# Attention with a linear branch: exponentials in two halves, the output bias ahead of the norms, and two VectorE steps moved

## The diff under test

Three things. The exponential of a slot is issued as two instructions of two heads each, each adding 1 to the semaphore that got 2 before; those who wait on that semaphore are unchanged. On GpSimd the bias of the output tile comes ahead of `rstd` and `rn` in a step. On VectorE the state additions of a block come at slot 14 of the step that computed them, not at slot 1 of the next, and the division of the linear branch's output comes in slot 6 ahead of the sum, not in slot 5 behind it.

```diff
@@ GpSimd
             for s in range(FIRST, LAST + 1):
                 n, t = prepared(s), norm_tile(s)
+                if out_tile(s) is not None:
+                    add_bias(out_tile(s))
                 if t is not None:
                     rstd_of(t)
                 if n is not None:
                     pool.wait_ge(ss_kept, n + 1)
                     pool.wait_ge(rns_done, n)
                     g_.tensor_tensor(rn[:], ss[:], minus_half[:], ALU.pow).then_inc(rn_done, 1)
-                if out_tile(s) is not None:
-                    add_bias(out_tile(s))
@@ ScalarE, exps
                 act.wait_ge(scored, i + 1)
-                s_.activation(prob[i % 3][:], ps[:, 0:HG, :], ACT.Exp, bias=-SHIFT, scale=inv_c[:, g:g + 1] if wide else 1.0 / CQK
-                              ).then_inc(exped, 2)
+                for p in range(2):
+                    if wide:
+                        s_.activation(prob[i % 3][:, 2 * p:2 * p + 2, :], ps[:, 2 * p:2 * p + 2, :], ACT.Exp, bias=-SHIFT,
+                                      scale=inv_c[:, g:g + 1]).then_inc(exped, 1)
+                    else:
+                        s_.activation(prob[i % 3][:, 2 * p:2 * p + 2, :], ps[:, 2 * p:2 * p + 2, :], ACT.Exp, bias=-SHIFT,
+                                      scale=1.0 / CQK).then_inc(exped, 1)
@@ VectorE, step
-                    if kt == 1 and p is not None:
-                        states(p)
...
                             keep_x(t, X0)
+                        if p is not None:
+                            divide_o(p)
...
                         mask(n, 0)
+                        states(n)
...
-                    if kt == 5 and p is not None:
-                        divide_o(p)
```

## What the kernel has to compute

```python
xn = _layernorm(x)
# linear branch, for every token t
S_kv = S_kv + einsum('bhd,bhe->bhde', kt, vt);  z = z + kt        # q, k = elu(.) + 1
out_t = einsum('bhd,bhde->bhe', qt, S_kv) / (einsum('bhd,bhd->bh', qt, z) + EPS)
# softmax branch
q_scaled = (q / norm(q) + query_embedding) * softplus(temperature)
attn = softmax(einsum('bhqd,bhkd->bhqk', q_scaled, k) / sqrt(hd))
h = einsum('bhqk,bhkd->bhqd', attn, v)
out = (h * masked_gates.sum(-1, keepdims=True)) @ Wp.T + bp
x = x + linear(xn) @ wo + out
```

## Baseline

| | before |
|---|---|
| median of three runs | 4108.06 us |
| the profiled execution, its span | 4108.06 us, 4106.2 us |
| TensorE busy | 3903.4 us (95%) |
| VectorE busy | 3425.3 us (83%) |
| ScalarE busy | 2754.2 us (67%) |
| GpSimd busy | 362.2 us (9%) |
| mean of one exponential, L903 | 1878 ns, x1024 |
| mean of one rstd, L690; of one rn, L729 | 605 ns; 2933 ns |
| GpSimd idle ahead of the bias, L704, until y landed | 474.8 us, 58 times |

### One profiled run, no edit

One profiled execution on the slowest core, in us unless ns is written; L12 is line 12 of the kernel. 1 busy time (PEld: TensorE's weight loads), 2 busy tenths in 40 slices (PEclk: granted clock), 3 DMA queues, 4 the chain that ended last, 5 costly groups with the idle time before them and its releaser, 6 DMA issues.

```text
span 4106.2 us, 87938 instructions
## 1 busy us (share of the span) xinstructions
PE 3903.4 (95%) x36031; PEld 1602.8 (39%) x36032; DVE 3425.3 (83%) x3532; ACT 2754.2 (67%) x2809; POOL 362.2 (9%) x229
## 2 busy tenths in 40 slices
PE   3889999999999999999999999999999999999999
PEld 1543333333334434444434434434433343443323
DVE  5668888888888888888888888889788788888887
ACT  2457777777776667677667676667666666666663
POOL 3100000000000000000000000100000000000121
PEclk8899999999999999999999999999999999999999
DMA  5322212221122223223222322323222221321223
GB/s 212 105 63 57 70 50 59 58 69 54 53 79 84 80 60 100 71 64 93 75 74 75 87 62 86 90 59 89 65 59 75 74 70 54 90 63 56 73 82 110
DMA packets 366538, 313.07 MB, mean 76 GB/s; under 512 B 159448, under 2 KB 314552, under 8 KB 365492
## 3 DMA queue, kind: packets, MB, share of 16 engines
q1 hardware_dynamic: 365412, 298.98, 24.8%
q10 hardware_dynamic: 720, 8.39, 0.5%
HBM read 231.26 MB, written 76.01 MB: 75 GB/s over the span
## 4 chain that ended last, share of the span: by engine, by line
PE 84%; ACT 10%; issue 2%; DVE 2%; SPq 1%; DMA 1%; ACTq 0%; POOL 0%; DVEq 0%; POOLq 0%
PE ps L1220 19%; PE ps L1206 19%; PE ps L1079 17%; ACT prob L903 9%; PE ps L1087 8%; PE ps L1176 8%; PE ps L1124 3%; PE ps L1104 2%; PE ps L1150 2%; PE ps L1132 2%; PE ps L1116 2%; PE ps L1145 1%; SPq L429 1%; PE ps L1187 0%; DVE acc L1751 0%
## 5 line engine op out<-in xcount | busy, mean ns | idle before, releaser
L903 ACT ACTIVATE prob<-ps 128x2048 f32<-128x2048 f32 x1024 | 1923.5, 1878 | 555.5 <-PE ps L1206 550.9
L1751 DVE TENSOR_TENSOR acc<-acc,prob 128x2048 f32<-128x2048 f32 x896 | 2079.6, 2321 | 103.6 <-ACT prob L903 87.5
L1220 PE MATMUL ps<-prob,v 128*32 128x512 f32 x8192 | 1091.0, 605 | 0.0
L1206 PE MATMUL ps<-q_hi,k_hi 32*128 32x512 f16 x4096 | 422.4, 384 | 97.4 <-ACT prob L903 97.4
L1206 PE MATMUL ps<-q_lo,k_hi 32*128 32x512 f16 x4096 | 411.6, 374 | 0.0
L1206 PE MATMUL ps<-q_hi,k_lo 32*128 32x512 f16 x4096 | 411.6, 374 | 0.0
L1079 PE MATMUL ps<-x_hi,w_hi 128*128 128x512 f16 x1024 | 393.9, 385 | 3.0 <-ACT rdl L856 2.3
L1079 PE MATMUL ps<-x_lo,w_hi 128*128 128x512 f16 x1024 | 391.8, 383 | 0.0
L1079 PE MATMUL ps<-x_hi,w_lo 128*128 128x512 f16 x1024 | 391.5, 382 | 0.0
L1176 PE MATMUL ps<-wop_hi,fin 128*128 128x512 f16 x1024 | 331.8, 382 | 3.9 <-DMA y<-in_x 2.2
L1220 PEld LDWEIGHTS ps<-prob,v 128*32 128x32 f32 x8192 | 161.1, 108 | 433.6 <-issue 433.6
(11 more groups left out here) (261 smaller groups left out, 4518.0 us busy)
## 6 DMA issues: line engine op xcount, KB each, us to landing
x_hi<-xhi_scratch SPq DMA_DIRECT2D x64, 512.0 KB, 6.6
x_lo<-xlo_scratch SPq DMA_DIRECT2D x64, 512.0 KB, 8.0
x_in<-in_x SPq DMA_DIRECT2D x64, 256.0 KB, 7.5
rq<-rq_scratch SPq DMA_DIRECT2D x64, 256.0 KB
rdl<-rdl_scratch SPq DMA_DIRECT2D x64, 256.0 KB
y<-in_x SPq DMA_DIRECT2D x64, 256.0 KB, 6.1
out<-y SPq DMA_DIRECT2D x64, 256.0 KB, 5.9
rden<-rden_scratch SPq DMA_DIRECT2D x63, 256.0 KB
```

The costliest lines, as they stand in the source:

```text
L903: s_.activation(prob[i % 3][:], ps[:, 0:HG, :], ACT.Exp, bias=-SHIFT, scale=inv_c[:, g:g + 1] if wide else 1.0 / CQK).then_inc(exped, 2)
L1206: last = t_.matmul(bank[h], kk[rows32(h), cols128(kt)], qq[rows32(h), :], start=(kk is kh and qq is qh), stop=(kk is kl and not wide))
L1220: last = t_.matmul(bank[OUT][rows32(h), :], v[m // NB % 2][:, kt, rows32(h)], prob[i % 3][:, h, :], start=(kt == 0), stop=(kt == TT - 1))
L1751: v_.tensor_tensor(acc[:], acc[:], prob[i % 3][:], ALU.add).then_inc(summed, 1)
```

## Timing with the edit

Run time went up by 0.84%.

The change made the kernel 0.84% slower: 4141.1 us, median of four runs (4140.5 to 4141.8), against 4107.4 us; ratio 1.0084, 95% interval 1.0069 to 1.0097.

What follows compares the result with a forecast made beforehand. The prediction took TensorE to bound the stage, the chain of waits being 84% matmul. It summed 4108 + 50 (split exponentials) + 84 (bias first) + 0 (VectorE moves) = 4242, say 4240 us, range 4165 to 4320.

Steps and rivals of the forecast that it cites:

- the direction: Whole kernel: predicted slower with chance 0.94, same 0.03, faster 0.03.
- Split exponentials: ScalarE's exponential: consumers still wait for both halves, two halves cost about 0.19 us more; +50 us in all.
- 197 critical ones: Exponentials at L903 on the chain of waits, 197 of 1024; splitting them costs 37 us, nearly critical ones about 13 more.
- Bias first, the stall: GpSimd's rstd and rn wait for y, so in-order VectorE stands about 6.6 us at the normalisation.
- Bias first, the sum: VectorE's late sum delays the exponential three tiles on; perhaps 1.9 us in each of 44 early-output-tile steps, +84 us.
- counter-case: Three probability buffers absorb the VectorE stall, filler products hide longer exponentials, state additions use a later gap: about 4100 us.
- The moves of VectorE: VectorE's four state additions (1.3 us) and the division of o change place only: 0.

## Looking back

### Why the forecast had the direction and missed the size

A step here is one of the 64 attention steps, a slot one of its 16 key tiles; a step's excess is how much longer it took than before, from its first exponential to the next step's, and its head is ScalarE's copy of `hm` behind that first exponential.

**What the change cost, by cause.** The traces give 34.7 us in the steps and 2.8 us ahead of them. The bias in first place on GpSimd is the larger cause: with it put back alone the steps lost 14.8 us and not 34.7, so it is worth 20 us. The split exponential is worth 15 us: alone, it made the steps 15.1 us longer and the kernel 4122.0 against 4107.8 us. The two VectorE moves are worth nothing in the steps by themselves (-0.4 us, in a run that had them alone and took 4111.7 us), but a part of the bias's cost needs the division's new place: with the division alone put back, the steps lost 26.1 us, 8.6 less.

**Split exponentials, forecast +50 us, measured +15: the price of a cut was mis-sized.** The mechanism held, and so did the number of slots: everybody still waits for both halves, and 15.1 us at 0.06 us a cut is 252 slots, where the forecast had 197 critical ones and some more that were nearly so, about 263 in all at its price of 0.19 us. The price was 0.06 us and not 0.19. The mistake was in reading two rows: 1.77 us for 2048 columns was a distance from start to start, while 0.59 us for 512 columns was a duration. Taken both as durations, 1.88 and 0.59 give 0.84 ns a column and 1.02 us for a half, which is what the trace after shows (1022 ns); the halves then start 0.92 us apart, the first still running for 0.1 us, so a pair lasts 1.94 us. The Trainium skill, "ScalarE: Activation LUTs", section "What ACT_TABLE_LOAD costs", gives 186 ns and 0.833 ns a column for an ACTIVATE with immediate scale and bias, and an overlap of about 93 ns between neighbours. By that a cut would cost an estimated 186 - 93 = 93 ns; the trace agrees on the rate, with (1878 - 1022) ns over 1024 columns, 0.836 ns, and has a smaller cost, 60 ns, which decides.

**Bias first, the stall: right for the step that was read, too long for the usual one.** The forecast said that rstd would come only after y had landed, and that VectorE, in order, would stand at the normalisation for 6.6 us. In that same step it stood 6.24 us, the exponential of slot 6 came 0.73 us late (forecast 1.2) and the step took 2.16 us longer (forecast 1.9). That the last two figures are close is in part luck: most of the 2.16 us came behind that exponential, where ScalarE waited 3.1 us for the division, whose move the forecast had at 0. The forecast's own end times give a stall of 6.9 us and not 6.6 (rstd ends at 2050.2, the normalisation was due at 2043.3), and the row of the bias, which takes 1.86 us from 2048.01, gives its end as 2049.9 and not 2049.6; neither matters for the size. But before the change the bias of that step began 18.5 us behind the step's head, the latest of the 28 steps with both a bias and a layer norm; their mean is 16.7 us. Over the 28 steps the normalisation moved from 13.8 to 18.7 us behind the head, 4.9 us.

**Bias first, the sum: 1.9 us times 44 steps was the step that failed (+84 us forecast, +20 measured).** Two things were wrong in it. The stall at the normalisation, from which the 1.9 us was worked out, exists only in the 28 steps with a layer norm; the 16 other steps with a bias have a stall at the norm of q, and with the bias first alone (kernel 4123.5 us) they lost 0.9 us together. And a delay wasn't passed on in proportion; it was passed on above a threshold. Before, the transposes of the normalised tile began 5.8 us behind its end, and the sum of slot 3 ended 5.7 us ahead of the exponential that needs its buffer. A stall of 4.9 us fits in: with the bias first alone, that exponential came 0.12 us late on average and half of the 28 steps lost 0.16 us or less. With 2.9 us more on GpSimd in each of the 44 steps, the threshold is passed everywhere: steps with a layer norm lost 3.4 us and the 16 others 2.1 us (medians), and the kernel took 4241.8 us. The forecast had this very argument as its counter-case, buffers that absorb the whole stall, and as to the buffers it holds for most steps.

**The moves of VectorE, forecast 0: right alone, wrong together with the stall.** The division fell behind the stall and behind two more VectorE instructions. ScalarE, in order, came to the split of o first and waited 2.07 us in a usual step, and the two copies of v and the next exponential ran late behind it. With the division put back in slot 5 the wait in such a step was 0.70 us, TensorE again came last, and steps 16 to 43 together took 8.3 us less. In the changed kernel these steps had lost 16.0 us up to slot 8 beyond what the split alone cost there; with the division back, 1.4 us. They lost more after slot 12 instead (8.7 us against 2.5), so that the gain was 8.3 and not 14.6 us. Ahead of the steps the moves may cost some microseconds: the three kernels with the division in slot 6 needed 253.1 to 256.6 us to the first exponential, the changed kernel with the division put back 251.5, and the four with neither move 247.4 to 252.0. That cause was not isolated.

**The path by which the bias first alone lost most of its time was missing.** VectorE stays about 1.1 us behind from the sum of slot 8 on, as it has next to no idle time there, and it frees the bank of the output product that late. The cushion is small: before, that add ended 0.8 to 1.0 us ahead of TensorE's next product into the bank. With the bias first alone TensorE waited for it 12 times between 1200 and 2850 us, up to 1.3 us, and 12.8 us of the 15.9 us that steps 16 to 43 lost arose after slot 12. The forecast did say that VectorE has little idle time left to catch up, but it charged that to every step, without the consumer that would feel it. Nor does the length of the stall say which steps lose: two of the four that lost over 1 us had stalls of 4.4 and 4.8 us, as usual. In these two VectorE had more other work, 25.9 and 25.5 us between slots 5 and 13 before the change against 24.1 in the usual step, and came to the add 2.1 and 2.6 us late.

### What to carry to other kernels

A wait put ahead of in-order work costs what exceeds the slack of its consumers, and not of the first ones alone: here 5.8 us of slack right behind the stall held, and 0.8 us ten slots later didn't. Read the slack (the time from the producer's end to its consumer's start) for each consumer, in a usual step and in the worst, before multiplying by the number of steps, and count only the steps in which the wait exists. Take the price of cutting an instruction from two durations or from two distances between starts, never from one of each. Put an instruction that waits for a DMA last in its engine's list, and check moves of other instructions against the stalls that the rest of a change makes. That the last place is best for such an instruction was seen in this kernel alone.

### What the runs showed of the hardware

VectorE's sum of two tiles in SBUF and GpSimd's add of the bias in SBUF slow each other, and in nearly every case it is the one that starts second that becomes longer. Two places before the change:

```profile
1314.26 1.26 POOL L704 TENSOR_TENSOR y<-y,bp 128x512 f32<-128x512 f32 x1 [6.00 <-DMA y<-in_x]
1314.55 3.12 DVE L1751 TENSOR_TENSOR acc<-acc,prob 128x2048 f32<-128x2048 f32 x1 [0.28 <-ACT prob L903]
...
1802.46 2.29 DVE L1751 TENSOR_TENSOR acc<-acc,prob 128x2048 f32<-128x2048 f32 x1 [0.28 <-ACT prob L903]
1802.76 3.13 POOL L704 TENSOR_TENSOR y<-y,bp 128x512 f32<-128x512 f32 x1 [6.59 <-DMA y<-in_x]
```

Over all sums, worked out from the traces: before, 76 of them overlapped a bias and took 2.71 us on average, 3.37 us at most, against 2.285 us for those overlapping nothing on GpSimd. The 29 that only had a bias begin during them took 2.29 us, the 43 that only began during a bias 2.96 us. The bias itself took 1.26 us when VectorE stood or came second, and up to 3.43 us when it came second. The power of 128x16 does nothing of the kind: 29 sums that overlapped it, in the kernel with the bias first alone, took 2.284 us. The groups of the sum before and after show the relief that the stall brought: the bias now runs while VectorE waits.

```profile
L1751 DVE TENSOR_TENSOR acc<-acc,prob 128x2048 f32<-128x2048 f32 x896 | 2079.6, 2321 | 103.6 <-ACT prob L903 87.5
```

```profile
L1756 DVE TENSOR_TENSOR acc<-acc,prob 128x2048 f32<-128x2048 f32 x896 | 2053.4, 2292 | 32.2 <-ACT prob L908 15.6
```

These 26 us less on VectorE bought no time, since VectorE isn't the bound of the steps. The Trainium skill, "GPSIMD Engine Reference", section "8. Key points", says that GpSimd shares its SBUF interfaces with VectorE and contends with instructions that have two SBUF inputs; the trace agrees for the bias add, and shows nothing of it for the small power.
